# Weights of layer one split earlier, in attention passes 5 to 7, and ScalarE's norm copies in another order

## The diff under test

In the attention passes: ScalarE makes the high parts of wqkv in pass 5 (before: pass 6), of wo and w2 in pass 6 and of w1 in pass 7 (before: all three in layer step 0). The low parts go to GpSimd: wqkv at the end of pass 5, wo and w2 at the end of pass 6, w1 at the end of pass 7 (before: VectorE, and GpSimd for w2). The buffer from which w1 is split lies in the attention's place now, and is loaded in pass 6. The high and low part of the first layer input are made in pass 7, and the first projection stands before the transposes of the probabilities in the tail. In the layer steps: ScalarE's squares and norms of tiles 2 and 3 go in another order around the FFN's affine passes, the copy of Q's first tile goes ahead of the norm of tile 3, and the affine pass and GpSimd's subtraction that follows it go by halves.

```diff
--- before.py
+++ after.py
@@ -243,8 +243,6 @@
     QKW = 2 * D
 
     front = Places(nc, C.att_at, 2 * B * TT * D * 4)
-    stage_q = front.sb("aw_stage", [P, KD, 3 * INNER])
-    wraw = stage_q[:, 0, :].rearrange("p (k n) -> p k n", k=3 * KD)
     whi = front.sb("aw_hi", [P, KD, 3 * D], F32R)
     wlo = front.sb("aw_lo", [P, KD, 3 * D], F32R)
 
@@ -255,6 +253,10 @@
     hlo = front.sb("a_hlo", [P, KD, N], F32R)
     raw = front.sb("a_raw", [P, 2, QKW])
     t2 = front.sb("a_t2", [P, 2, QKW])
+    place = front.next
+    stage_q = front.sb("aw_stage", [P, KD, 3 * INNER])
+    stage1 = nc.alloc_sbuf_tensor_at("aw_stage1", [P, KD, W1T * P], F32, offset=place)
+    wraw = stage_q[:, 0, :].rearrange("p (k n) -> p k n", k=3 * KD)
     rot = front.sb("a_rot", [P, TT, QKW])
 
     back = Places(nc, C.ffn_at, 6 * N * 4)
@@ -299,8 +301,9 @@
     def pipeline(e, step):
 
         step(0, True, False)
-        with e.Fori(1, B - 2) as i:
+        with e.Fori(1, B - 3) as i:
             step(i, True, True)
+        step(B - 3, True, True)
         step(B - 2, True, True)
         step(B - 1, True, True)
         step(B, False, True)
@@ -338,6 +341,8 @@
             if back:
                 ge(sp, S["o_sb"], TT * i)
                 sp.dma_start(s_v[bass.ds(i - 1, 1)].rearrange("b p t d -> p b t d"), O[:, :, :].unsqueeze(1)).then_inc(S["out_dma"], 16)
+            if isinstance(i, int) and i == B - 2:
+                W.load_w1(sp, 0, stage1)
         pipeline(sp, step)
         sp.wait_ge(S["out_dma"], 16 * (B + 1))
 
@@ -362,10 +367,19 @@
                     tab = sinT[:, t, :].rearrange("p (c s) -> p c s", s=2).unsqueeze(1).broadcast_to([P, 2, D // 2, 2])
                     pool.tensor_tensor(dst[:, :, :, 0], src[:, :, :, 1], tab[:, :, :, 0], ALU.mult).then_inc(S["t2_done"], 1)
                     pool.tensor_tensor(dst[:, :, :, 1], src[:, :, :, 0], tab[:, :, :, 1], ALU.mult).then_inc(S["t2_done"], 1)
+            if isinstance(i, int) and i == B - 3:
+                for c in range(3):
+                    W.low_wqkv(pool, 0, stage_q, c)
+                pool.wait_ge(WS["wq_lo"], 3)
+                pool.memset(stage1[:, :, 2 * HFULL * P:], 0.0).then_inc(WS["w1pad"], 1)
             if isinstance(i, int) and i == B - 2:
                 layer_tables()
-            if not front:
+                W.low_wo(pool, 0)
+                W.low_w2(pool, 0)
+            if isinstance(i, int) and i == B - 1:
                 first_low(pool)
+                for k in range(KD):
+                    W.low_w1(pool, 0, stage1, k)
         pipeline(pool, step)
 
     def scalar(act):
@@ -414,14 +428,22 @@
 
         def prepare(i, part):
 
+            if isinstance(i, int) and i == B - 3:
+                W.high_wqkv(act, 0, stage_q, part)
             if isinstance(i, int) and i == B - 2:
-                W.high_wqkv(act, 0, stage_q, part)
+                if part == 0:
+                    W.high_wo(act, 0)
+                elif part == 1:
+                    W.high_w2(act, 0)
+            if isinstance(i, int) and i == B - 1:
+                if part < KD:
+                    W.high_w1(act, 0, stage1, part)
+                else:
+                    first_high(act)
 
         def step(i, front, back):
             if front:
                 high(i)
-            else:
-                first_high(act)
             if back:
                 softmax(i, 0)
             if front:
@@ -560,9 +582,6 @@
             if front:
                 rotate(i, 2)
                 rotate(i, 3)
-            if isinstance(i, int) and i == B - 2:
-                for c in range(3):
-                    W.low_wqkv(dve, 0, stage_q, c)
         statistics(0)
         moments(0)
         normal(0)
@@ -654,11 +673,12 @@
                 scores(i, 0)
                 scores(i, 1)
                 scores(i, 2)
+            if not front:
+                first_projection(pe, 0)
+            if back:
                 p_transposes(i, 0)
             if front:
                 project(i, 0)
-            else:
-                first_projection(pe, 0)
             if back:
                 p_transposes(i, 1)
                 values(i, 0)
@@ -815,7 +835,6 @@
 
     def sync(sp):
 
-        W.load_w1(sp, 0, stage1)
         sp.wait_ge(S["s_ps"], UNITS * B)
         W.load_wqkv(sp, 1, stage)
         sp.wait_ge(S["wo_ps"], B)
@@ -866,8 +885,10 @@
         def step(i, la, lf, last=False):
             attn, ffn = la is not None, lf is not None
             def low_f():
-                ge(pool, S["affine_done"], i)
-                pool.tensor_tensor(flo[:, :, :], dF, fhi[:, :, :].bitcast(F32), ALU.subtract).then_inc(S["f_lo"], 1)
+                for k in range(KD):
+                    ge(pool, S["affine_done"], KD * (i - 1) + k + 1)
+                    last = pool.tensor_tensor(flo[:, k, :], dF[:, k], fhi[:, k, :].bitcast(F32), ALU.subtract)
+                last.then_inc(S["f_lo"], 1)
 
             if attn:
                 add(i, 0)
@@ -898,8 +919,6 @@
                         inv = inv.rearrange("p (h t) -> p h t", h=2)
                         pool.tensor_tensor(pr[:, :, P:2 * P], pr[:, :, P:2 * P], inv[:, :, 0:1].broadcast_to([P, 2, P]), ALU.mult)
                         pool.tensor_tensor(pr[:, :, 2 * P:], pr[:, :, 2 * P:], inv[:, :, 1:2].broadcast_to([P, 2, 2 * P]), ALU.mult).then_inc(S["p_done"], 1)
-            if attn and not ffn:
-                W.low_w2(pool, 0)
         pipeline(pool, step)
 
     def scalar(act):
@@ -916,14 +935,17 @@
             ge(act, S["lnq_done"], n)
             act.activation(rn[:, t, :], lnq[:, t, :], ACT.Exp, scale=-0.5).then_inc(S["rn_done"], 1)
 
+        def copy_v(i, t):
+            ge(act, S["proj_ps"], 3 * (TT * i + t) + 3)
+            act.activation(V[:, t, :], proj_of[(3 * t + 2) % 4], ACT.Copy).then_inc(S["v_sb"], 1)
+
         def evacuate(i, t):
 
             square_of(i, t, 0)
             if t:
                 inverse_norm(i, t - 1)
             square_of(i, t, 1)
-            ge(act, S["proj_ps"], 3 * (TT * i + t) + 3)
-            act.activation(V[:, t, :], proj_of[(3 * t + 2) % 4], ACT.Copy).then_inc(S["v_sb"], 1)
+            copy_v(i, t)
 
         def high(b, n):
 
@@ -997,10 +1019,8 @@
                     last = act.activation(fhi[:, k, :], dF[:, k], ACT.Identity, scale=W.gcol[:, lf, k:k + 1], bias=W.bcol[:, lf, k:k + 1])
                 last.then_inc(S["f_hi"], 1)
 
-            def affine():
-                for k in range(KD):
-                    last = act.activation(dF[:, k], dF[:, k], ACT.Identity, scale=W.gcol[:, lf, k:k + 1], bias=W.bcol[:, lf, k:k + 1])
-                last.then_inc(S["affine_done"], 1)
+            def affine(k):
+                act.activation(dF[:, k], dF[:, k], ACT.Identity, scale=W.gcol[:, lf, k:k + 1], bias=W.bcol[:, lf, k:k + 1]).then_inc(S["affine_done"], 1)
 
             if not attn:
 
@@ -1013,7 +1033,8 @@
                 inverse_deviation()
                 act.preload_act_table_set(SILU)
                 high_f()
-                affine()
+                for k in range(KD):
+                    affine(k)
                 for n in range(10, 14):
                     silu(n)
                 for j in range(HT):
@@ -1032,27 +1053,33 @@
                 evacuate(i, 1)
             if attn and ffn:
                 inverse_deviation()
-            if attn and not ffn:
-                W.high_wo(act, 0)
-            if attn:
-                evacuate(i, 2)
-            if ffn:
+            if attn:
+                square_of(i, 2, 0)
+                inverse_norm(i, 1)
+                square_of(i, 2, 1)
+            if attn and ffn:
                 high_f()
-                affine()
-            if attn:
-                evacuate(i, 3)
+            if attn:
+                copy_v(i, 2)
+                square_of(i, 3, 0)
+            if attn and ffn:
+                affine(0)
+            if attn:
+                inverse_norm(i, 2)
+                square_of(i, 3, 1)
+            if attn and ffn:
+                affine(1)
+            if attn:
+                copy_v(i, 3)
+                q_evac(i, 0)
                 inverse_norm(i, 3)
-            if attn and not ffn:
-                W.high_w1(act, 0, stage1, 0)
             for j in range(HT):
                 if ffn:
                     gelu(i, j, lf, attn)
                 if ffn and j:
                     u_high(i, j - 1, attn)
-                if attn and j < TT:
+                if attn and 0 < j < TT:
                     q_evac(i, j)
-                if attn and not ffn and j == 0:
-                    W.high_w1(act, 0, stage1, 1)
                 if attn and j == 1:
                     high((i + 1) % B, i + 2)
             if attn:
@@ -1073,8 +1100,6 @@
                     if last and u == UNITS + 3:
                         for c in range(3):
                             W.high_wqkv(act, 1, stage, c)
-                if not ffn:
-                    W.high_w2(act, 0)
                 if turn:
```

(9 more changed lines are left out.)

## The computation

```python
xn = layernorm(x)
s = causal_attention(xn, w_q, w_k, w_v)      # one head of 256, rotary q and k
h = xn
for l in range(2):                           # 8 heads of 64, window 128
    q, k, v = split(shift_token(h) @ wqkv[l], 3)
    q, k = l2norm(q) * q_scale[l], l2norm(k) * k_scale[l]
    q, k = rotary_xpos(q, k)
    h = h + local_attention(q, k, v) @ wo[l]
    f = layernorm(shift_token(h)) * ln_g[l] + ln_b[l]
    a, g = split(f @ w1[l] + b1[l], 2)
    h = h + (a * gelu(g)) @ w2[l] + b2[l]
out = x + s * silu(h)
```

## Where the time went without the edit

| what | value |
|---|---|
| median of 3 runs | 1458.84 us |
| the profiled execution's own time | 1461.67 us |
| its span | 1459.1 us |
| PE busy | 1385.5 us (95%) |
| VectorE (DVE) busy | 964.3 us (66%) |
| ScalarE (ACT) busy | 875.6 us (60%) |
| GpSimd (POOL) busy | 761.8 us (52%) |
| 170 to 195 us (the pass before the attention tail): PE busy | 21.93 us of 25.00, clock 1.00 |
| 211.3 to 239.8 us (layer step 0, up to its scores): PE busy | 19.48 us of 28.50, clock 0.85 |
| 239.8 to 278.6 us (rest of step 0): PE busy | 34.08 us of 38.80, clock 0.80 |
| 356 to 433 us (step 2): PE busy | 75.64 us of 77.00, clock 1.00 |

### Profiler output for the unedited kernel

The page is one execution under the profiler, slowest core; times in us unless marked ns, Lnnn a source line. Parts: engine busy times, 40 slices in busy tenths (PEclk is TensorE's granted clock), DMA queues, the critical chain, the costliest instruction groups (busy, mean ns, idle before and its releaser), DMA issues.

```text
span 1459.1 us, 24147 instructions
## 1 busy us (share of the span) xinstructions
PE 1385.5 (95%) x7740; PEld 1053.3 (72%) x7740; DVE 964.3 (66%) x2663; ACT 875.6 (60%) x2224; POOL 761.8 (52%) x515
## 2 busy tenths in 40 slices
PE   5999997999999999999999999999999999999987
PEld 5777775677777777777676767777777777777756
DVE  5767748666666666656576768675767666666656
ACT  3555545574757475656657575757574747475764
POOL 2324437483837373747464655656464737373710
PEclk9999997999999999999999999999999999999998
DMA  7011010000000000000001010000000000000036
GB/s 214 30 57 44 29 42 28 1 1 1 0 0 0 0 0 0 0 0 0 0 1 44 16 52 8 1 0 0 0 0 0 0 0 0 0 0 0 0 129 217
DMA packets 35241, 33.30 MB, mean 23 GB/s; under 512 B 8364, under 2 KB 32896, under 8 KB 35200
## 3 DMA queue, kind: packets, MB, share of 16 engines
q1 hardware_dynamic: 35200, 32.79, 7.1%
HBM read 24.39 MB, written 8.39 MB: 22 GB/s over the span
## 4 chain that ended last, share of the span: by engine, by line
PE 66%; ACT 13%; DVE 9%; issue 8%; POOL 2%; DMA 1%; ACTq 0%; SPq 0%; POOLq 0%; DVEq 0%
PE l_ring L1387 7%; PE l_psP L1371 7%; PE l_ring L798 7%; PE l_psF L1317 6%; PE l_psF L1405 6%; PE l_psP L798 5%; PE l_ring L1317 5%; PE l_psS L1328 5%; PE l_psF L1357 4%; ACT l_att L977 3%; PE l_psS L1340 3%; PE l_ring L612 2%; PE l_ring L1328 2%; DVE l_att L1100 2%; PE l_psS L1357 2%
## 5 line engine op out<-in xcount | busy, mean ns | idle before, releaser
L848 POOL TENSOR_TENSOR l_att<-l_att 128x1024 f32<-128x1024 f32 x64 | 153.0, 2403 | 311.6 <-DVE l_att L1100 311.6
L895 POOL TENSOR_TENSOR l_att<-l_att,l_rinv 128x1024 f32<-128x1024 f32 x64 | 121.3, 1895 | 68.8 <-DVE l_rinv L1157 67.2
L864 POOL TENSOR_TENSOR l_u_lo<-l_att,l_u_hi 128x512 fp32r<-128x512 f32 x90 | 115.2, 1289 | 63.2 <-ACT l_u_hi L952 63.2
L957 ACT ACTIVATE l_att<-l_psP 128x384 f32<-128x384 f32 (+1 forms) x128 | 70.2, 548 | 124.0 <-PE l_psP L1371 124.0
L1162 DVE COPY l_att<-l_psP 128x384 f32<-128x384 f32 (+1 forms) x128 | 78.9, 616 | 85.0 <-PE l_psP L1371 84.5
L1371 PE MATMUL l_psP<-ident,l_att 128*128 128x128 f32 x896 | 125.0, 280 | 2.0 <-DVE l_att L1162 1.5
L1371 PEld LDWEIGHTS l_psP<-ident,l_att 128*128 128x128 f32 x896 | 98.8, 141 | 33.0 <-issue 31.0
L855 POOL TENSOR_TENSOR l_att<-l_att,l_rn 128x1024 f32<-128x1024 f32 x64 | 121.8, 1926 | 0.0
L977 ACT ACTIVATE l_att<-l_psF,l_nb 128x256 f32<-128x256 f32 x256 | 117.9, 483 | 0.1
L1150 DVE CUSTOM_DVE_ANT_0 l_psF<-l_psF,w_mask 128x256 f32<-128x256 f32 x256 | 101.0, 455 | 24.1 <-issue 24.1
L1387 PE MATMUL l_ring<-l_att 128*64 128x256 f32 (+1 forms) x1024 | 112.4, 362 | 2.0 <-ACT l_att L957 1.4
(11 more groups left out here) (198 smaller groups left out, 4049.3 us busy)
## 6 DMA issues: line engine op xcount, KB each, us to landing
a_tables<-in_x SPq DMA_DIRECT2D x8, 512.0 KB, 4.3
scratch_s<-a_o SPq DMA_DIRECT2D x8, 512.0 KB, 3.2
l_att<-in_x SPq DMA_DIRECT2D x8, 512.0 KB, 7.9
l_att<-scratch_s SPq DMA_DIRECT2D x8, 512.0 KB, 8.9
out_dram<-l_att SPq DMA_DIRECT2D x7, 512.0 KB, 7.2
l_ffn<-in_w SPq DMA_DIRECT2D x4, 640.0 KB, 4.5
aw_stage<-in_wqkv SPq DMA_DIRECT2D x2, 768.0 KB, 5.9
l_att<-in_wqkv SPq DMA_DIRECT2D x2, 768.0 KB, 5.4
```

Source lines behind the costliest of these rows:

```text
L848: pool.tensor_tensor(rot[:, t, :], rot[:, t, :], t2[t % 2], ALU.add).then_inc(S["added"], 1)
L864: pool.tensor_tensor(U_lo[0:rows, j, :], gate_of(j, attn)[0:rows, :], U_hi[0:rows, j, :].bitcast(F32), ALU.subtract).then_inc(S["u_lo"], 1)
L895: pool.tensor_tensor(pr, pr, along(inv, 2 * P), ALU.mult).then_inc(S["p_done"], 1)
```

## Timing with the edit

Run time went down by 1.0%.

The kernel after the change takes 1443.37 us (median of 4 runs, 1442.77 to 1444.71) against 1458.63 us (4 runs, 1456.64 to 1459.71): a ratio of 0.9898, 95% interval 0.9881 to 0.9915, so 15.3 us less. The profiled execution took 1444.71 us, its span is 1442.9 us.

What follows compares the result with a forecast made beforehand. TensorE was taken to bound the layer steps almost alone. Gains of 1 + 0.5 + 4 + 5.7 = 11.2 us off 1458.63 us gave a forecast of 1447.5 us, range 1440.5 to 1454.

Steps and rivals of the forecast that it cites:

- the first Q copy: 15 later steps with attention: TensorE's 0.38 us wait for this copy goes once it precedes the norm; 5.7 us gained.
- the clock behind the first scores: First layer step: a higher granted clock, since TensorE idles less, may add some gain; no size given.
- First layer step, up to the scores: Scores start at about 236 instead of 239.78, with GpSimd's scalings bounding the transposes; 4 us gained.
- The attention passes and the tail: Last attention pass with a front: 1 us of TensorE's 2.73 us wait; tail: 0.5 us for the earlier first projection.
- the 1.73 us that the prediction held back: Pass 7: GpSimd's extra low parts, about 6 us, end near its first rotary product; only 1 of 2.73 us counted.
- The low part of the FFN input: Later steps with attention: the split affine pass makes it some 0.3 us later, inside about 0.75 us of slack.
- the strongest way to a slower time: FFN input's low part misses slack in 15 steps (1 us each: about 1464 us), rotary products 4 us late; slower 0.03.

## Review

### Why the prediction was right in direction and range, and 4 us short

**The main cause, the first Q copy.** In each of the 15 later steps with attention, TensorE stood waiting for ScalarE's copy of Q's first tile, which stood behind a norm, a table load and a gelu. This was foreseen, and it is the largest part: the 15 steps went from 1127.25 to 1118.56 us, 8.7 us. The kernel before with that one copy moved needs 1118.60 us for them and took 1449.0 us against 1459.8; the kernel with all of the change except ScalarE's order and the split affine pass needs 1127.30 us. So the moved squares and the split affine pass bring nothing that can be seen in the steps.

**The term that was mis-sized.** The prediction took 0.38 us for each step, the idle time that the timeline prints, and came to 5.7 us, 3.0 too few. The profile counts that idle time from the modelled end of the matmul before. The starts tell more. In the kernel before, and then in the one after:

```profile
452.92 1.10 PE L1317 MATMUL l_ring<-l_flo,w_w_hi 128*128 128x512 f32 x4
454.40 1.06 PE L1340 MATMUL l_psS<-ident,l_att 128*128 128x128 f32 x8 [0.38 <-ACT l_att L935]
```

```profile
443.76 1.09 PE L1335 MATMUL l_ring<-l_flo,w_w_hi 128*128 128x512 f32 x4
444.70 1.03 PE L1358 MATMUL l_psS<-ident,l_att 128*128 128x128 f32 x8
```

Start to start it is 1.48 us with the wait and 0.94 without: 0.54 us of stall where 0.38 was printed, because without a wait the next matmul starts before the modelled end of the last one. Over 15 steps that is 8.1 of the 8.7 us; a whole step is 0.57 to 0.60 us shorter. The second term that fell short, the clock behind the first scores, had no number; it is below.

**First layer step, up to the scores.** The forecast was 4 us, with VectorE's low parts of w1 as what held the scores and GpSimd's scalings as the next bound. It was 15.25 - 11.33 = 3.9 us, and with only these two subtractions moved within the step the scores came 3.1 us earlier. In the kernel after, GpSimd's scalings end at 228.63 + 3.77 = 232.40, and the last transposes stand behind them, as forecast. That the size fits so well is partly luck, since two errors cancel. The forecast left the scalings where they were, 9.5 us behind the first transposes of the step (224.53 to 234.03); they end 8.3 us behind them (224.07 to 232.40). And it took 1.9 us from there to the scores, 1.2 of them for eight transposes; it took 3.0 us, with the clock at 0.50 from 230 to 238 us, where eight transposes take about 1.95 us and not 1.04.

**First layer step, behind the scores.** This is what the change won between the first scores of layer step 0 and step 1. The prediction said that a higher clock "may add some" and gave it no number; it was 43.07 - 39.42 = 3.65 us in the profiled executions. With 32 matmuls whose output nobody uses put in the waits of the old kernel's step 0 the granted clock stayed at 1.00, the stretch took 38.49 us, and the kernel took 1455.1 us against 1459.8, though no other engine had less to do. So the waits of 4.40 and 2.89 us in the old step 0 had a second price that the idle column doesn't show. What the clock costs is not one number. Another execution of the old code for this stretch took 40.80 us: in the first 12.7 us behind the scores it had a granted clock of 0.63, the profiled kernel before 0.52, and the latter fell to half clock once more, for about 3 us near 266 us. Against 40.80 us the change won 1.4 us here and the fillers 2.3, against the profiled kernel before 3.65 and 4.6. In the change itself the clock is read from the profile (0.84 in those 12.7 us) and not tested apart from the work that it takes off the other engines.

The Trainium skill, TensorE: Matmul & The Clock Gate, section "What's actually happening", says that the array runs at 1.2 GHz after idling and at 2.4 GHz after sustained work. The traces agree: the granted clock was 1.00 up to 228 us and 0.50 to 0.51 from there to 234 in the kernel before, the fall lying inside a wait of 4.40 us (225.6 to 230.0), and it was 1.00 throughout with fillers in that wait.

**The attention passes and the tail.** The forecast was 1.5 us less: 1 us of TensorE's wait of 2.73 us in pass 7 (the last pass with a front), and 0.5 for the earlier first projection. In the profiled executions, pass 5 to step 0 took 100.23 us before and 100.57 after. Three more executions of the old code for these passes took 101.8 us each, so the gain is 1.3 us against those and -0.3 against the profiled one of before. Two things work against each other. The wait of 2.73 us in pass 7 is gone, all of it, with the dip of the clock that came with it in three of the four executions of the old code. GpSimd's additional low parts end at 177.5 us, and its first rotary product of pass 7 starts right behind them, where it started at 178.7 before. So they delay nothing, and the 1.73 us that the prediction held back for them came too. But the passes 5 and 6 together became 1.5 us longer (45.13 to 46.64 us from the x transposes of pass 5 to those of pass 7), 1.3 of them in pass 5; the prediction put this at nothing. What the traces show in pass 5 is that GpSimd now subtracts the low parts of wqkv while VectorE adds up the last rotary tile of pass 5. The timelines of VectorE and GpSimd in the kernel after:

```profile
140.00 1.21 DVE L537 TENSOR_TENSOR a_rot<-a_rot,a_t 128x512 f32<-128x512 f32 x1
...
142.50 2.76 DVE L537 TENSOR_TENSOR a_rot<-a_rot,a_t 128x512 f32<-128x512 f32 x1
...
141.88 7.94 POOL L161 TENSOR_TENSOR w_wq_lo<-aw_stage,w_wq_hi 128x1024 fp32r<-128x1024 f32 x3
```

The addition took 2.76 us, and TensorE's transposes of that tile waited 1.16 us. No run kept the wqkv subtraction on VectorE beside the other moves, so this is read from the traces and not tested.

**The low part of the FFN input.** It was forecast to come about 0.3 us later and stay inside its slack of 0.75 us, and the strongest way to a slower time was that it wouldn't. It came as forecast: in step 3 it is there 16.22 us behind the mean before (433.07 to 449.29) and 16.52 after (423.92 to 440.44), 0.44 us ahead of its first matmul at 440.88, and the list of TensorE's waits has no row for it. The 1464 us of that slower way leave out the 4 us for delayed rotary products; with them it is 1458.84 + 15 + 4 - 9.7 = 1468.

**The sum.** The forecast added up to 11.2 us, and the medians gave 15.3. The Q copy brought 3.0 more than forecast and the clock behind the scores 3.65 that had no number; the attention passes brought 1.8 less in the profiled executions. By the profiled spans: 8.7 + 3.9 + 3.65 + 0.5 (up to step 0, of which 0.8 lies before pass 5, in code that both share) - 0.5 (the last stretch) = 16.2 us, of which the medians keep 15.3.

### What to carry to other kernels

Where one engine is nearly full, look for its small waits that come back in every step, and for what stands ahead of the releaser in its own engine's order: moving one copy ahead of an instruction that waits for something else was worth 8.7 us over 15 steps here, more than the removal of all weight work from step 0. Size such a stall from start to start, with and without it, since the printed 0.38 us left out 30% of 0.54. Add to a long wait of TensorE what its matmuls can lose at half clock afterwards; a few filler matmuls in the wait show how much that is, and more than one profiled execution shows how far it varies (here by 2.3 us).

### What the runs showed of the hardware

- Useless matmuls can pay: 32 more of them, put where TensorE waited, made the kernel 4.65 us faster (ratio 0.9969, 0.9957 to 0.9982), by keeping the granted clock at 1.00 from 223 to 250 us where it had been 0.73 and 0.52.
- The same wait doesn't always cost the clock. In pass 7 the profiled kernel before waited 2.73 us and went on at 1.00; the kernel with the Q copy first, with the same code there, waited 2.72 us and went on at half clock, and so did the two other kernels with that code; the stretch up to step 0 was about 1.6 us longer in all three. In the same way a wait of 1.44 us in step 0 was followed by half clock in the profiled kernel before (16 matmuls in 3.10 us) and one of 1.43 us by full clock with the Q copy first (1.73 us). The timeline of PE in the kernel with the Q copy first in pass 7, and its busy times by stage:

```profile
172.08 2.10 PE L630 MATMUL l_psS<-a_qk 128*128 128x384 f32 x4 [2.72 <-ACT a_p L401]
```

```profile
172.00:174.00 2.00, 1.92 (x5) 0.90 (x6) 1.64 (x5) 1.00 (x3) 0.00 (x0) 0.73 0.00 0
174.00:176.00 2.00, 2.00 (x7) 1.62 (x6) 0.83 (x3) 0.84 (x4) 0.00 (x0) 0.50 0.00 0
```

- VectorE's addition of two SBUF tiles (0.69 us where GpSimd is idle) took 2.76 us beside GpSimd's subtraction. It ended at 145.26; less 0.69 that is 144.57, just when the first of GpSimd's three subtractions was over, if they took equal times (141.88 + 7.94 / 3 = 144.53). It looks like waiting for the whole instruction and not like sharing. The Trainium skill, SBUF — State Buffer, section "SBUF: two separate sides", says that the port pair which the two engines share is an exclusive lock, taken for a whole instruction, by VectorE instructions with two SBUF inputs among others; this trace agrees, with the addition done 0.73 us after 144.53.
